# Delta steps of an 11-tile pipeline: another order of the blocks on three engines, a level semaphore split in two, and waits of their own for the masked products

## The chip, the core and the metric

The kernel runs on one core of a Trainium2 chip. That core has a matrix engine (TensorE, PE in the rows, with its weight loads as PEld), a vector engine (VectorE, DVE), an activation engine (ScalarE, ACT), GpSimd (POOL) and SyncE (SP), each with a program of its own that it runs strictly in the order in which it was written. They meet only at semaphores. The metric is the device time of one execution, in microseconds, as the median of the runs.

## The reference, cut to what matters

A vision tower of four layers over 32 images with 37 tokens each (width 256). The last layer is the one at hand: it reads the sum of the third layer's experts, applies a delta-rule attention and a gated MLP, and then a mixture of 64 routed experts with a shared one.

```python
def _delta_scan(q, k, v, beta):
    def step(S, inp):
        q_t, k_t, v_t, b_t = inp
        Sk = jnp.einsum('bij,bj->bi', S, k_t)
        S = S + b_t[:, None, None] * (v_t - Sk)[:, :, None] * k_t[:, None, :]
        o_t = jnp.einsum('bij,bj->bi', S, q_t)
        return (S, o_t)
...
h = h + _L3_attn_ref(_layernorm(h, axis=-1), ...)   # norm, q k v beta, moving average of v, delta scan, MLP
h = h + _L3_ffn_ref(_layernorm(h, axis=-1), ...)    # 64 routed experts, 8 per token, and a shared one
```

The kernel doesn't scan token by token. For a tile of three images (111 tokens) it solves the triangular system that the scan amounts to: the inverse of "one plus a strictly lower matrix" is built by levels, where level 0 comes from masks and each of the levels 1 to 5 takes two pairs of products and one subtraction.

## The kernel before

All of it is hand-written: there is no scheduler, and the order in which blocks are called in one loop per engine is the order of the engine's instructions. The function is `delta_mixture3`. Its first part is a software pipeline over 11 tiles in 15 steps s = 0 to 14 (DVE and ACT start one step earlier, DVE ends one later). In each step five tiles are in work: f = s (front: normalise, project, products), l = s-1 (the levels and the solve), o = s-2 (attention's output, the MLP's up), m = s-3 (the MLP's down, the router's logits), r = s-4 (choice of experts, places, shared expert). A block is left out where its tile does not exist, so steps 4 to 10 are full, 0 to 3 fill and 11 to 14 drain. After the steps a loop over the 64 experts follows; PE enters it when the rows that POOL scattered have been read back.

Blocks that the change and the prediction speak of, with the lines that the rows show:

- PE: `turn_x` (L2814, transposes into bank 1), `project_qkz` (L2824 and L2828), `project_v` (L2834), `turn_ema` (L2842), `turn_qk` (L2850), `products` (L2857: the matrices G and mt into bank 1), `turn_low` (L2862), `level_C` (L2866, L2867), `level_X` (L2871, L2872), `solve` (L2876), `attend` (L2881), `project_o` (L2887), `up` in two halves (L2905), `down` (L2912), `logits` (L2924), `positions` (L2929, L2931), `shared_up` (L2936), `shared_down` (L2945).
- DVE: `add_experts` (L2405 to L2414), `average` (L2430, the moving average), `lower` (L2435 makes the lower matrix, L2436 the masked products mt), `split_levels` (L2440 to L2445), `correct` (L2449, once a level), `add_attention` (L2453), `add_mlp` (L2471 to L2477), `invert` (L2481), `shift` (L2492, L2494), `gate` (L2465, L2467), `choose` (L2499 to L2507), `place` (L2512 to L2522), `add_shared` (L2532).
- ACT: `copy_CX` (L2686, once a level), `copy_v` (L2665), `copy_q` (L2658 to L2660), `roots` (L2670, behind a load of the Sqrt table at L2742 and ahead of one of the Exp table at L2747), `scale_k` (L2674), `copy_qk` (L2682), `scale_bv` (L2678), `copy_U` (L2690).
- POOL: for each tile 8 scatters (L2631) into `slots_x`, in the tiles' order, each tile behind its `idx_ready` (the last instruction of `place`, L2522); after the last of them the experts' rows may be read.

A round of a level goes from PE to ACT to PE to DVE and back: `level_C`, `copy_CX`, `level_X`, `correct`. One semaphore, `XY_ready`, counted both the start of a tile's levels (the end of `split_levels`) and the five `correct`s, so level 1 of tile i waited for 6i + 1. The norms' roots form another chain: `add_mlp` and `mean_square` and `scale_k_beta` write one small tile, a drain on DVE signals `q3_ready`, ACT takes the roots, DVE inverts, and `scale_k`, `rms_norm` and `normalise_rows` follow.

Of the kernel before, what the change touches and what calls it, by code (L numbers as in the profile page):

```python
# [62 lines left out]
LEVELS = 6  # L63
# [2169 lines left out]
def delta_mixture3(nc, M):  # L2233
# [5 lines left out]
    with ExitStack() as ctx:  # L2239
# [55 lines left out]
        low_ready, CT_made, XY_ready = sem("low_ready"), sem("CT_made"), sem("XY_ready")  # L2295
# [48 lines left out]
        with nc.Block(name="delta_mixture3") as block:  # L2344
# [35 lines left out]
            def _(v):  # L2380
# [52 lines left out]
                def lower(i):  # L2433
                    v.wait_ge(G_made, i + 1)
                    stt(low, pG, beta[:, i:i + 1], small(M, "strict"), MUL, MUL).then_inc(low_ready, 1)  # L2435
                    tt(mt[i % 2][:, :], pmt, small(M, "mtm"), MUL)  # L2436
# [102 lines left out]
                for s in range(-1, T + 5):  # L2539
                    f, l, o, m, r = s, s - 1, s - 2, s - 3, s - 4  # L2540
                    if there(m):
# [5 lines left out]
                    if there(r - 1):  # L2547
                        add_shared(r - 1)
                    if there(o):
                        add_attention(o)  # L2550
                    if there(l):
                        correct(l, 2)
                    if there(r):
                        place(r)
                    if there(m):
                        add_mlp(m)
                    if there(f + 1):
                        add_experts(f + 1)
                    if there(l):
                        correct(l, 3)  # L2560
                    if there(o):
                        carry_attention(o)
                    if there(f):
                        scale_k_beta(f)
                    if there(o):
                        mean_square(o)
                    if s < T + 3:
                        v.drain().then_inc(q3_ready, 1)
                    if there(f):
                        average(f)  # L2570
                    if s < T + 3:
                        invert(s)
                    if there(m):
                        normalise_rows(m)
                    if there(o):
                        rms_norm(o)
                    if there(l):
                        correct(l, 4)
                    if there(f + 1):
                        normalise(f + 1)  # L2580
                    if s == -1:
                        fold("norm2", wg, wu)
                        v.drain().then_inc(folded2, 1)
                    if there(r):
                        gate_shared(r)
                    if there(f):
                        lower(f)
                    if there(l):
                        correct(l, 5)
                    if there(m):  # L2590
                        shift(m)
                    if there(f):
                        split_levels(f)
                    if there(o):
                        gate(o, 0)
# [53 lines left out]
            def _(a):  # L2649
# [73 lines left out]
                for s in range(-1, T + 4):  # L2723
                    f, l, o, m, r = s, s - 1, s - 2, s - 3, s - 4
                    if there(r):
                        exponent(r)
                    if there(l):
                        copy_CX(l, 1)
                    if there(f):
                        copy_x(f)  # L2730
                    if there(o):
                        copy_o(o)
                    if there(l):
                        copy_CX(l, 2)
                    if there(o):
                        square_sum(o)
                    if there(f):
                        copy_q(f)
                    if there(l):
                        copy_CX(l, 3)  # L2740
                    if s < T + 3:
                        a.preload_act_table(ACT.Sqrt)  # L2742
                    if there(f):
                        copy_v(f)
                    if s < T + 3:
                        roots(s)
                        a.preload_act_table(ACT.Exp)  # L2747
                    if there(l):
                        copy_CX(l, 4)
                    if there(f):  # L2750
                        scale_k(f)
                    if there(r):
                        tanh_shared(r)
                    if there(f):
                        scale_bv(f)
# [6 lines left out]
                    if there(f):  # L2762
                        copy_qk(f)
# [45 lines left out]
            def _(pe):  # L2809
# [7 lines left out]
                def turn_x(i):  # L2817
                    pe.wait_ge(xn_ready, i + 1)
                    turn(pxT, xn).then_inc(x_turned, 1)

                def project_qkz(i, y):
                    pe.wait_ge(xT_ready, i + 1)
# [8 lines left out]
                def project_v(i):  # L2831
                    for c in range(2):
# [41 lines left out]
                def solve(i):  # L2874
                    pe.wait_ge(XY_ready, 6 * i + LEVELS)
# [74 lines left out]
                for s in range(T + 4):  # L2950
                    f, l, o, m, r = s, s - 1, s - 2, s - 3, s - 4
                    if there(l):
                        level_C(l, 1)
                    if there(f):
                        turn_x(f)
                    if there(o):
                        attend(o)
                    if there(l):
                        level_X(l, 1)
                    if there(o):  # L2960
                        project_o(o)
                    if there(r):
                        positions(r)
                    if there(l):
# [5 lines left out]
                    if there(f):  # L2970
                        project_qkz(f, o)
                    if there(l):
                        level_C(l, 3)
                    if there(f):
                        project_v(f)
                    if there(l):
                        level_X(l, 3)
                    if there(r):
                        shared_up(r)
                    if there(l):  # L2980
                        level_C(l, 4)
                    if there(f):
                        turn_ema(f, m)
                    if there(m):
                        turn_rows(m)
                    if there(o):
                        turn_xn2(o)
                    if there(l):
                        level_X(l, 4)
                    if there(f):  # L2990
                        turn_qk(f, r - 1)
# [4 lines left out]
                    if there(f):  # L2996
                        products(f)
# [6 lines left out]
                    if there(f):  # L3004
                        turn_low(f)
# [201 lines left out]
```

## Time and profile before

| | us |
|---|---|
| median of 3 runs | 1519.23 (1517.93 to 1523.86) |
| the profiled execution | 1514.95 |
| its span, first to last instruction | 1513.1 |
| first to last start of `level_C`, tile 0 to tile 10 | 988.1 to 1232.5 |
| steps 4 to 10, by `level_C` of level 1 | 1055.88 to 1219.11, seven steps |
| last scatter of POOL | 1284.66 |

Times inside the execution are counted from the span's start. A step is taken from one start of level 1 to the next. In the rows of a timeline a line gives the start, the length, the engine, the line of the kernel, and in brackets how long the engine had been idle and what ended that. For waits of PE there are two measures, the idle time of the matmuls and that of the weight loads (PEld), which run ahead of the matmuls.

### The profile page before, as it was taken

To read this page: it belongs to the slowest core of one execution; us is meant where nothing else is said; L and a number is where in the kernel's file an instruction comes from. 1 tells how busy PE (TensorE), PEld (TensorE's weight loads), DVE (VectorE), ACT (ScalarE), POOL (GpSimd) and SP (SyncE) were. 2 spreads that over 40 slices of the span, in tenths; PEclk is the share of its full clock that TensorE was granted. 3 is DMA by queue.
4 is the path that set the end of the run, shared out by engine and by line. 5 is a ranking of instruction groups with operands and counts; after the bars stand their busy time and mean duration, and the time that the engine had idled before them with its cause. 6 is when DMAs were issued, how large, how long until landed. Compare 5 with 4: busy or idle time off the path is not lost. (4 is left out here: it accounts for less than half of the span.)

```text
span 1513.1 us, 21847 instructions
## 1 busy us (share of the span) xinstructions
PE 1211.1 (80%) x7258; PEld 979.3 (65%) x7258; DVE 709.8 (47%) x2019; ACT 559.4 (37%) x1488; POOL 386.6 (26%) x287
## 2 busy tenths in 40 slices
PE   3999984799998589857879829578898985799992
PEld 2888873787887366633346517357777774788882
DVE  3877763011011588833567644435666653222223
ACT  3544441233322244433433424433434431233331
POOL 0000034012212210000000070410275457345552
PEclk9999985899999799967989859869999996899996
DMA  7820014799995810000095124530032123699997
GB/s 232 260 82 1 19 32 113 262 313 301 306 311 170 280 35 1 1 0 0 1 334 164 55 64 143 138 72 11 14 85 63 43 59 80 164 286 295 298 302 176
DMA packets 136806, 210.54 MB, mean 139 GB/s; under 512 B 34678, under 2 KB 108203, under 8 KB 129400
## 3 DMA queue, kind: packets, MB, share of 16 engines
q1 hardware_dynamic: 91430, 171.76, 35.2%
q0 software_dynamic: 40064, 31.94, 11.1%
q10 hardware_dynamic: 5202, 5.45, 1.1%
q8 instruction: 59, 0.97, 0.2%
q14 instruction: 51, 0.42, 0.1%
HBM read 137.98 MB, written 70.83 MB: 138 GB/s over the span
## 5 line engine op out<-in xcount | busy, mean ns | idle before, releaser
L2631 POOL DMA_INDIRECT slots_x<-d_rows,d_idx x88 | 119.3, 1356 | 73.8 <-DVE d_idx L2522 47.5
L2643 POOL DMA_INDIRECT sum<-yT,d_rows x64 | 99.0, 1547 | 104.6 <-ACT yT L2789 101.0
L3030 PE MATMUL bank<-d_eT,d_wgu 128*96 128x128 f32 x1024 | 123.5, 274 | 0.8 <-ACT d_eT L2776 0.8
L1076 PE MATMUL bank<-yT,f_big 128*128 128x128 f32 x832 | 103.1, 284 | 18.8 <-DMA f_b<-in_b 18.1
L3030 PEld LDWEIGHTS bank<-d_eT,d_wgu 128*96 128x96 f32 x1024 | 116.3, 164 | 1.5 <-ACT d_eT L2776 1.4
L1076 PEld LDWEIGHTS bank<-yT,f_big 128*128 128x128 f32 x832 | 98.5, 198 | 28.4 <-DMA f_b<-in_b 27.5
L908 ACT ACTIVATE x<-bank,f_big 128x128 f32<-128x128 f32 x208 | 59.4, 368 | 144.7 <-PE bank L1076 144.7
L754 DVE TENSOR_TENSOR yT<-bank,f_b 128x256 f32<-128x256 f32 x26 | 11.0, 425 | 210.5 <-PE bank L1087 210.5
L2603 DVE TENSOR_TENSOR w_tok<-w_tok,bank 96x256 f32<-96x256 f32 x64 | 26.7, 417 | 154.7 <-ACT w_tok L2783 154.7
L1087 PE MATMUL bank<-f_big,x 128*128 128x256 f32 x416 | 93.9, 379 | 0.0
L805 POOL DMA_INDIRECT h<-yT,f_xe x26 | 40.3, 1550 | 193.2 <-DMA h<-yT,f_xe 155.6
L1087 PEld LDWEIGHTS bank<-f_big,x 128*128 128x128 f32 x416 | 77.1, 190 | 9.4
L2621 POOL DMA_INDIRECT yT<-y,y_rows x22 | 31.9, 1450 | 157.8 <-DVE h L2407 93.4
L3040 PE MATMUL bank<-d_wd,w_tok 96*128 96x256 f32 x256 | 66.0, 379 | 0.5 <-DVE w_tok L2605 0.5
L1920 POOL TENSOR_TENSOR h<-h,small 111x256 f32<-111x256 f32 x11 | 7.7, 703 | 208.0 <-DVE s_xn L1869 208.0
L2783 ACT ACTIVATE w_tok<-bank 96x256 f32<-96x256 f32 x64 | 24.3, 380 | 82.5 <-PE bank L3030 82.5
L2449 DVE TENSOR_TENSOR w_l1f<-w_l1f,bank 111x222 f32<-111x222 f32 x55 | 21.1, 384 | 67.6 <-PE bank L2872 67.6
L772 POOL TENSOR_TENSOR h<-h,f_big 111x256 f32<-111x256 f32 x11 | 7.9, 715 | 172.2 <-DVE f_big L576 137.2
L2905 PE MATMUL bank<-w_l1a,w_l3a 128*128 128x111 f32 x352 | 47.3, 293 | 0.0
L3019 PE MATMUL bank<-small,d_rows 128*128 128x128 f32 x128 | 25.6, 283 | 26.1 <-DMA d_rows<-slots_x 21.1
L3040 PEld LDWEIGHTS bank<-d_wd,w_tok 96*128 96x128 f32 x256 | 43.5, 190 | 4.4 <-DVE w_tok L2605 0.9
L2905 PEld LDWEIGHTS bank<-w_l1a,w_l3a 128*128 128x128 f32 x352 | 45.5, 210 | 0.1
(505 smaller groups left out, 2849.8 us busy)
## 6 DMA issues: line engine op xcount, KB each, us to landing
f_big<-in_w SPq DMA_DIRECT2D x26, 1028.0 KB, 8.6
f_big<-in_w SPq DMA_DIRECT2D x26, 1024.0 KB, 5.8
d_wgu<-in_gu SPq DMA_DIRECT2D x64, 384.0 KB, 5.4
d_wd<-in_down SPq DMA_DIRECT2D x64, 192.0 KB, 6.6
slots<-zero SPq DMA_DIRECT2D x9, 1161.0 KB, 10.4
slots<-zero SPq DMA_DIRECT2D x1, 10368.0 KB, 32.1
slots_x<-zero SPq DMA_DIRECT2D x1, 10272.0 KB, 48.1
d_rows<-slots_x SPq DMA_DIRECT2D x64, 160.5 KB, 4.2
```

The costliest lines, as they stand in the source:

```text
L805: nc.gpsimd.indirect_dma_start(out=hd, out_offset=bass.IndirectOffsetOnAxis(ap=xe[j % NX][:, D + 1:RW].bitcast(I32), axis=0), in_=ye[j % N ...
L908: last = nc.scalar.activation(hid[j % 2][:, c, :], M.bank[UP[j % 2] + half][:, f * 128:(f + 1) * 128], ACT.Gelu, bias=bias[:, c:c + 1])
L1076: last = mm(M.bank[UP[j % 2] + half][:, f * 128:(f + 1) * 128], wj[:, k, c * 128:(c + 1) * 128], xeT[j % 2][:, k, :], start=(k == 0), stop ...
L1087: last = mm(M.bank[Y[j % 2]][:, 0:D], hid[j % 2][:, f, :], wj[:, f, :], start=(f == 0), stop=(f == FC - 1))
L2603: tt(hide[b], sge[b], gu[:, 0:2, :], MUL)
L2621: nc.gpsimd.indirect_dma_start(out=got[i % 4][k][0:n, :], out_offset=None, in_=M.dram["y_2"], in_offset=bass.IndirectOffsetOnAxis(ap=M.y_r ...
L2631: nc.gpsimd.indirect_dma_start(out=M.dram["slots_x"], out_offset=bass.IndirectOffsetOnAxis(ap=idx[:, i, k:k + 1], axis=0), in_=rows[:, i, ...
L2643: nc.gpsimd.indirect_dma_start(out=M.dram[f"sum{e % NY}"], out_offset=bass.IndirectOffsetOnAxis(ap=xe[e % NB][:, D + E3:RW].bitcast(I32), ...
L2905: last = mm(four(pup[half])[:, 2 * j + f, :], w[:, k, n:n + 128], x2T[:, k, :], start=(k == 0), stop=(k == 1))
L3019: last = nc.tensor.transpose(M.bank[EX[b]][:, k * CAP:(k + 1) * CAP], xe[e % NB][:, k * 128:(k + 1) * 128], ident128)
L3030: last = mm(M.bank[EGU[b]][0:FH, f * CAP:(f + 1) * CAP], wgu[e % NB][:, k, f * FH:(f + 1) * FH], eT[b][:, k, :], start=(k == 0), stop=(k = ...
L3040: last = mm(M.bank[EY[b]][:, 0:D], hide[b][:, f, :], wd[e % NB][:, f, :], start=(f == 0), stop=(f == 1))
```

## The change

Four things, all within the steps; nothing is computed differently, and each block keeps its instructions.

- The blocks of a step stand in another order on DVE, ACT and PE.
- `XY_ready` is split: `XY_begun` counts the ends of `split_levels`, `XY_ready` the `correct`s alone.
- `lower` signals `mt_ready` after the masked products, and `turn_x` waits for it; `turn_low` waits for `x2T_ready` of the tile two steps back, and `split_levels` for the last `level_C` of the tile before. These hold the buffers that the old order kept apart by itself.
- The wait for `xT_ready` moves from `project_qkz` to `project_v`, which now comes first.

```diff
                 def split_levels(i):
+                    if i:
+                        v.wait_ge(CX_made, 5 * i)
...
-                    tt(XY[i % 2][:, 1, :], ident, ClT[:, 0, :], SUB).then_inc(XY_ready, 1)
+                    tt(XY[i % 2][:, 1, :], ident, ClT[:, 0, :], SUB).then_inc(XY_begun, 1)
...
                 def turn_x(i):
                     pe.wait_ge(xn_ready, i + 1)
+                    if i:
+                        pe.wait_ge(mt_ready, i)
...
                     pe.wait_ge(low_ready, i + 1)
+                    if i >= 2:
+                        pe.wait_ge(x2T_ready, i - 1)
...
                 def level_C(i, level):
-                    pe.wait_ge(XY_ready, 6 * i + level)
+                    if level == 1:
+                        pe.wait_ge(XY_begun, i + 1)
+                    else:
+                        pe.wait_ge(XY_ready, 5 * i + level - 1)
```

On PE the order in a full step, in block names: before, level_C 1, turn_x, attend, level_X 1, project_o, positions, level_C 2, down, level_X 2, project_qkz, level_C 3, project_v, level_X 3, shared_up, level_C 4, turn_ema, turn_rows, turn_xn2, level_X 4, turn_qk, logits, level_C 5, products, up 0, level_X 5, turn_low, up 1, solve, shared_down. After: attend, turn_x, level_C 1, project_o, project_v, level_X 1, positions, project_qkz, level_C 2, down, level_X 2, level_C 3, level_X 3, shared_up, turn_ema, level_C 4, turn_xn2, turn_qk, turn_rows, level_X 4, products, logits, level_C 5, turn_low, up 0, level_X 5, up 1, solve, shared_down.

PE in a full step, from `down` to the weights of the fourth level, before (the bank is the PSUM bank that is written; L2871 and L2872 are a `level_X`, L2866 and L2867 a `level_C`):

```order
L2912 MATMUL bank7<-w_l3a,w_l2a 111x256 x4
L2871 MATMUL bank0<-w_l2a,w_l1f 111x111
L2872 MATMUL bank0<-w_l2a,w_l1f 111x111
L2824 MATMUL bank1<-w_l3a,w_l0a 111x512 x2
L2828 MATMUL bank3<-d_wz,w_l0a 111x1 x2
L2866 MATMUL bank0<-w_l1f 111x111
L2867 MATMUL bank0<-w_l1f,w_l0a 111x111
L2834 MATMUL bank2<-w_l0a,w_l3a 128x111 x4
L2871 MATMUL bank0<-w_l2a,w_l1f 111x111
L2872 MATMUL bank0<-w_l2a,w_l1f 111x111
L2936 MATMUL bank6<-xT,w_l3f 96x111 x8
```

The same stretch on PE after, where `level_C` is L2876 and L2877, `level_X` L2881 and L2882, `down` L2922, `shared_up` L2946 and `turn_ema` L2847:

```order
L2922 MATMUL bank7<-w_l3a,w_l2a 111x256 x4
L2881 MATMUL bank0<-w_l2a,w_l1f 111x111
L2882 MATMUL bank0<-w_l2a,w_l1f 111x111
L2876 MATMUL bank0<-w_l1f 111x111
L2877 MATMUL bank0<-w_l1f,w_l0a 111x111
L2881 MATMUL bank0<-w_l2a,w_l1f 111x111
L2882 MATMUL bank0<-w_l2a,w_l1f 111x111
L2946 MATMUL bank6<-xT,w_l3f 96x111 x8
L2847 MATMUL bank7<-small,w_l1a 111x128 x2
L2876 MATMUL bank0<-w_l1f 111x111
L2877 MATMUL bank0<-w_l1f,w_l0a 111x111
```

The two projections (L2824, L2828 and L2834) have left the second and third level for the start of the step, and the second `level_X`, the third `level_C` and the third `level_X` now follow each other with nothing in between.

DVE at the end of a step and the start of the next, before (L2449 is `correct`, L2465 and L2467 are `gate`, L2499 begins `choose`):

```order
L2435 SCALAR_TENSOR_TENSOR w_l2a<-bank,d_beta,small 111x111
L2436 TENSOR_TENSOR w_l1f<-bank,small 111x111
L2449 TENSOR_TENSOR w_l1f<-w_l1f,bank 111x222
L2492 TENSOR_REDUCE d_s<-bank 111x1
L2494 TENSOR_SCALAR w_l2a<-bank,d_s 111x64
L2440 TENSOR_TENSOR w_l0a<-w_l2a,small 111x666
L2442 TENSOR_TENSOR w_l1f<-bank,small 111x666
L2444 TENSOR_TENSOR w_l1f<-small,w_l0a 111x111
L2445 TENSOR_TENSOR w_l1f<-small,w_l1f 111x111
L2465 SCALAR_TENSOR_TENSOR w_l2a<-w_l2a,bank 128x222
L2467 SCALAR_TENSOR_TENSOR w_l2a<-w_l2a,bank 128x222
L2465 SCALAR_TENSOR_TENSOR w_l2a<-w_l2a,bank 128x222
```

DVE after, from the end of `split_levels` (`correct` is L2452, `gate` L2468 and L2470, `add_experts` L2406 to L2415, `choose` begins at L2502):

```order
L2447 TENSOR_TENSOR w_l1f<-small,w_l0a 111x111
L2448 TENSOR_TENSOR w_l1f<-small,w_l1f 111x111
L2452 TENSOR_TENSOR w_l1f<-w_l1f,bank 111x222
L2468 SCALAR_TENSOR_TENSOR w_l2a<-w_l2a,bank 128x222
L2470 SCALAR_TENSOR_TENSOR w_l2a<-w_l2a,bank 128x222
L2406 TENSOR_TENSOR yT<-yT 111x256
L2408 TENSOR_TENSOR h<-h,yT 111x256
L2410 BN_STATS d_st6n<-h 111x6
L2412 BN_AGGR d_mvn<-d_st6n 111x2
L2414 TENSOR_SCALAR d_q<-d_mvn 111x1
L2415 TENSOR_SCALAR d_q<-d_mvn 111x1
L2468 SCALAR_TENSOR_TENSOR w_l2a<-w_l2a,bank 128x222
```

The fifth `correct` has moved behind `split_levels`, and the six instructions of `add_experts` stand between the two `gate`s, ahead of `choose`.

PE around `products`, before:

```order
L2850 MATMUL bank4<-small,w_l0a 128x111 x4
L2924 MATMUL bank5<-w_l3f,xT 111x64 x2
L2866 MATMUL bank0<-w_l1f 111x111
L2867 MATMUL bank0<-w_l1f,w_l0a 111x111
L2857 MATMUL bank1<-w_l1a 111x111 x4
L2905 MATMUL bank6<-w_l1a,w_l3a 128x111 x8
L2871 MATMUL bank0<-w_l2a,w_l1f 111x111
L2872 MATMUL bank0<-w_l2a,w_l1f 111x111
L2862 MATMUL bank2<-small,w_l2a 111x111
```

PE around `products` (now L2862), after (`turn_qk` is L2855, `turn_rows` L2817, `logits` L2934, `turn_low` L2869):

```order
L2855 MATMUL bank4<-small,w_l0a 128x111 x4
L2817 MATMUL bank3<-small,d_rows 128x111 x2
L2881 MATMUL bank0<-w_l2a,w_l1f 111x111
L2882 MATMUL bank0<-w_l2a,w_l1f 111x111
L2862 MATMUL bank1<-w_l1a 111x111 x4
L2934 MATMUL bank5<-w_l3f,xT 111x64 x2
L2876 MATMUL bank0<-w_l1f 111x111
L2877 MATMUL bank0<-w_l1f,w_l0a 111x111
L2869 MATMUL bank2<-small,w_l2a 111x111
```

`products` stands one level earlier, and `turn_low` ahead of both halves of `up` instead of between them. On ACT `copy_qk` moves with it, from behind the fifth `copy_CX` to right behind the fourth, and `copy_v` from behind the Sqrt table to behind the first `copy_CX`.

## Rows read from the trace of the kernel before

**Rows 1.** Busy time by stretch: length, busy time of each engine, granted clock, DMA.

```profile
core 0: us, PE busy (x) PEld busy (x) DVE busy (x) ACT busy (x) POOL busy (x), PEclk, DMA share, GB/s
988.06:1055.88 67.82, 56.14 (x323) 44.84 (x323) 28.46 (x92) 26.71 (x71) 8.23 (x6) 0.81 0.14 31
1055.88:1219.11 163.23, 148.81 (x1086) 125.34 (x1086) 104.04 (x384) 69.95 (x196) 81.65 (x60) 1.00 0.22 52
1219.11:1239.80 20.69, 18.45 (x123) 16.11 (x124) 11.16 (x42) 7.23 (x18) 10.11 (x8) 0.92 0.21 50
1024.14:1031.07 6.93, 6.06 (x28) 5.80 (x29) 1.11 (x4) 0.78 (x2) 0.00 (x0) 0.51 0.01 2
```

**Rows 2.** Waits of PE's weight loads, steps 4 to 10: total, times, longest.

```profile
PEld bank L2857 <- ACT w_l1a L2682: 7.3, 7, 1.0
PEld bank L2842 <- DVE w_l1a L2430: 5.3, 7, 0.9
PEld bank L2866 <- DVE w_l1f L2445: 4.4, 8, 1.3
...
PEld bank L2866 <- DVE w_l1f L2449: 2.8, 7, 0.7
PEld bank L2814 <- DVE d_rows L2485: 2.6, 7, 0.5
PEld bank L2924 <- ACT xT L2711: 1.9, 5, 0.4
```

**Rows 3.** The same view, steps 1 to 3.

```profile
PEld bank L2866 <- DVE w_l1f L2445: 4.8, 3, 2.1
...
PEld bank L2857 <- ACT w_l1a L2682: 3.3, 3, 1.1
PEld bank L2842 <- DVE w_l1a L2430: 3.1, 3, 1.0
```

**Rows 4.** Timeline of PE in step 2: two halves of rounds with nothing between.

```profile
1014.49 0.36 PE L2866 MATMUL bank<-w_l1f 111*111 111x111 f32 x2
...
1015.48 0.45 PE L2871 MATMUL bank<-w_l2a,w_l1f 111*111 111x111 f32 x2 [0.43 <-ACT w_l2a L2686]
...
1018.45 1.06 PE L2834 MATMUL bank<-w_l0a,w_l3a 128*128 128x111 f32 x8
1019.36 0.45 PE L2871 MATMUL bank<-w_l2a,w_l1f 111*111 111x111 f32 x2
...
1020.48 0.45 PE L2866 MATMUL bank<-w_l1f 111*111 111x111 f32 x2 [0.48 <-DVE w_l1f L2449]
```

**Rows 5.** Timelines of full steps: DVE and PE, from lower to positions.

```profile
1121.08 0.33 DVE L2435 SCALAR_TENSOR_TENSOR w_l2a<-bank,d_beta,small 111x111 f32<-111x111 f32 x1 [1.71 <-PE bank L2857]
...
1123.56 0.22 DVE L2492 TENSOR_REDUCE d_s<-bank 111x1 f32<-111x64 f32 x1
...
1126.30 0.38 DVE L2465 SCALAR_TENSOR_TENSOR w_l2a<-w_l2a,bank 128x222 f32<-128x222 f32 x1
...
1128.54 0.20 DVE L2504 TENSOR_SCALAR w_l2a<-w_l2a 111x64 f32<-111x64 f32 x1
...
1129.10 0.32 PE L2929 MATMUL bank<-w_l2a,small 111*111 111x64 f32 x2
```

**Rows 6.** Timelines of a full step: add_mlp and add_experts on DVE, the roots on ACT.

```profile
1134.19 0.41 DVE L2471 TENSOR_TENSOR h<-h,bank 111x256 f32<-111x256 f32 x1
...
1135.52 0.42 DVE L2405 TENSOR_TENSOR yT<-yT 111x256 f32<-111x256 f32 x1
...
1137.42 0.38 DVE L2449 TENSOR_TENSOR w_l1f<-w_l1f,bank 111x222 f32<-111x222 f32 x1
...
1138.38 0.21 ACT L2670 ACTIVATE d_root<-d_q 111x5 f32<-111x5 f32 x1 [1.00 <-DVEq L2568]
...
1140.14 0.48 ACT L2674 ACTIVATE w_l0a<-bank,d_inv 111x256 f32<-111x256 f32 x1
```

**Rows 7.** Timeline of POOL: the first scatter of tile 9, in step 13.

```profile
1259.05 1.35 POOL L2631 DMA_INDIRECT slots_x<-d_rows,d_idx  x1 [1.84 <-DVE d_idx L2522]
```

More of the change, by code:

```diff
@@ L2540, in _ @@
                     f, l, o, m, r = s, s - 1, s - 2, s - 3, s - 4
+                    if there(f + 1):
+                        add_experts(f + 1)
                     if there(m):
@@ L2546, in _ @@
                         correct(l, 1)
-                    if there(r - 1):
-                        add_shared(r - 1)
                     if there(o):
                         add_attention(o)
-                    if there(l):
-                        correct(l, 2)
+                    if there(f):
+                        average(f)
                     if there(r):
                         place(r)
[L2555 to L2562, printed above, removed]
                     if there(f):
@@ L2566, in _ @@
                         mean_square(o)
+                    if there(l):
+                        correct(l, 2)
+                    if there(m):
+                        add_mlp(m)
                     if s < T + 3:
                         v.drain().then_inc(q3_ready, 1)
-                    if there(f):
-                        average(f)
+                    if there(r - 1):
+                        add_shared(r - 1)
+                    if there(l):
+                        correct(l, 3)
                     if s < T + 3:
                         invert(s)
+                    if there(o):
+                        rms_norm(o)
                     if there(m):
                         normalise_rows(m)
[L2575 to L2578, printed above, removed]
                     if there(f + 1):
@@ L2593, in _ @@
                         split_levels(f)
+                    if there(l):
+                        correct(l, 5)
                     if there(o):
@@ L2726, in _ @@
                         exponent(r)
+                    if there(o):
+                        copy_o(o)
+                    if there(f):
+                        copy_x(f)
                     if there(l):
@@ L2753, in _ @@
                         tanh_shared(r)
+                    if there(l):
+                        copy_CX(l, 4)
                     if there(f):
-                        scale_bv(f)
+                        copy_qk(f)
                     if there(m):
@@ L2762, in _ @@
                     if there(f):
-                        copy_qk(f)
+                        scale_bv(f)
                     if there(o):
@@ L2979, in _ @@
                         shared_up(r)
+                    if there(f):
+                        turn_ema(f, m)
                     if there(l):
                         level_C(l, 4)
+                    if there(o):
+                        turn_xn2(o)
                     if there(f):
-                        turn_ema(f, m)
+                        turn_qk(f, r - 1)
                     if there(m):
                         turn_rows(m)
-                    if there(o):
-                        turn_xn2(o)
                     if there(l):
@@ L2990, in _ @@
                     if there(f):
-                        turn_qk(f, r - 1)
+                        products(f)
                     if there(m):
@@ L2996, in _ @@
                     if there(f):
-                        products(f)
+                        turn_low(f)
                     if there(o):
@@ L3003, in _ @@
                         level_X(l, 5)
-                    if there(f):
-                        turn_low(f)
                     if there(o):
```

49 lines of the change are left out of this document (22 added, 27 removed).

## The prediction

> **What bounds the kernel now.** I read the busy time by stretch first, then PE's waits, then timelines of single steps. In steps 4 to 10 the seven steps take 163.23 us, 23.3 each, and the matmuls fill 148.81 of that at granted clock 1.00, the full one of the two levels (2.4 GHz); DVE is busy for 104, ACT for 70, POOL for 82 [rows 1]. So a full step is PE's work plus what PE waits for inside it, and the reader is to see how small that second part is. The weight loads' view of it is the better one, since a product starts when its weights are in and a stall shows there whole: its six larger lines sum to 7.3 + 5.3 + 4.4 + 2.8 + 2.6 + 1.9 = 24.3 us, 3.5 a step [rows 2]. Two smaller lines (attention's output, the norm's transposes) stand outside; I expect them to stay. Nothing in this change can take a matmul away, so 3.5 us a step is about the purse.
>
> The Trainium skill, page "Perfetto Trace Analysis", section "Identifying the Most-Contended Engine", says that matmul busy share misleads and that the share of LDWEIGHTS is the measure of headroom. By the trace the loads are busy 125.34 of 163.23 us, which would leave 5.4 us a step instead of the 2.1 that the matmuls leave; the waits, 3.5, lie between the two. What comes of the larger purse is a rival below.
>
> **Waits that go (steps 4 to 10).** (a) `products` waited for `copy_qk`, 7.3 us [rows 2], since that copy stood behind the fifth `copy_CX`. Now `turn_rows` and a `level_X` lie between `turn_qk` and `products`, about 0.65 us of cover against a wait of 1.04, and the copy is no longer behind a level that it does not need. I leave 0.2 a step, between 0 and 0.4: 1.4 for the seven. (b) `turn_ema` waited for the moving average, 5.3. The average now follows `add_attention`, and `copy_v` no longer stands behind the Sqrt table; `shared_up`, which PE does first, is several microseconds later. All of it goes. (c) Level 1 waited for the end of `split_levels`, 4.4. That now runs ahead of the fifth `correct`, and `attend` and `turn_x` stand ahead of level 1. All goes. (d) `level_C` behind a `correct`, 2.8: mostly the fourth level's, which gets `turn_ema` as cover; it goes, and comes back elsewhere, below. (e) The rows' transposes behind the norm, 2.6: `rms_norm` is now first, `turn_xn2` first on PE, `turn_rows` later. It goes. (f) `logits` behind `copy_rows`, 1.9: `products` is now in front. It goes.
>
> **Waits that come.** The second `level_X`, the third `level_C` and the third `level_X` now follow each other bare. Step 2 shows both halves bare: 1014.49 to 1015.48 from `level_C` to `level_X`, 0.99, and 1019.36 to 1020.48 from `level_X` to `level_C`, 1.12 [rows 4]. Of each about 0.45 is PE's own work (four passes), so 0.55 + 0.65 = 1.2 us a step is idle, 8.4 for the seven. This is the largest price, and a sure one.
>
> Second, the chain of the roots. `scale_k` releases `turn_qk`. From the start of the second `level_X` it takes 0.55 for that block, 0.38 for `correct`, 1.33 for `add_mlp` (1134.19 to 1135.52), and 2.24 from the roots to the end of `scale_k` (1138.38 to 1140.62, with the Exp table between) [rows 6]: 4.5, some 4.7 with the hand-overs. PE does meanwhile: 1.12 and 0.99 bare, then a `level_X` 0.45, `shared_up` (16 loads; at the 0.11 of `project_v`'s eight in 0.91 [rows 4] up to 1.8), `turn_ema`, `level_C` and `turn_xn2` together about 0.9: 5.2. It just fits; I leave 0.1 a step, between 0 and 1.0: 0.7.
>
> Third, DVE at the seam of two steps. `add_experts` (1.90, 1135.52 to 1137.42 [rows 6]) now stands between the gates, ahead of `choose`, and PE's `positions` waits for the mask. From `lower` DVE needs 0.5 for itself, 2.74 for `shift` and `split_levels` (1123.56 to 1126.30), 0.38 for the fifth `correct`, 1.90, and 2.44 for the two gates and `choose` up to the mask (1126.30 to 1128.74) [rows 5]: 8.0. PE took 8.0 from there to `positions` before (1121.08 to 1129.10 [rows 5]); less the 0.6 of (c), plus `project_v` 0.91, `logits` and a `level_C` of about 0.45 each, it is 9.2. So 1.2 us of slack covers it; without that cover up to 1.9 a step would be paid.
>
> The new waits themselves I cost at nothing. `mt_ready` is set by `lower`, over 5 us before the next step's `turn_x`. `split_levels` waits for a fifth `level_C` that stands on PE right ahead of the `turn_low` that it waits for anyway. `turn_low` waits for `copy_x2`; behind it stand `up` and the solve, but `turn_xn2` is six blocks earlier. `scale_bv` is moved behind the fifth `copy_CX`; its reader is the second `up`, behind the first.
>
> **The sum.** Steps 4 to 10: 24.3 - 8.4 - 1.4 - 0.7 = 13.8 us, 2.0 a step. Steps 1 to 3: the waits (a), (b), (c) are 3.3 + 3.1 + 4.8 = 11.2 there [rows 3]. Back come the bare rounds, 1.2 a step; `attend` at the head of the step behind `solve` and `copy_U` with no `shared_down` between, about a half round, 0.6; and the roots' chain without `shared_up`, 0.6: 7.2 for three. Net 4.0, between 0 and 8, as part of it runs at the lower clock (0.81 in the mean [rows 1]). Step 0 has nothing to overlap. Step 11 (20.69 us [rows 1]) has no front block; I count it like a full one, 2.0, between 0 and 4. After it POOL bounds: its 8 scatters a tile go in order, and ahead of tile 9 it had waited 1.84, of which 0.3 lies before any scatter [rows 7], so at most 1.5 can still be won; I take 0.5. The last 16 scatters and the experts' loop are untouched and follow as a block. In all 13.8 + 4.0 + 2.0 + 0.5 = 20.3 us.
>
> The profiled execution took 1514.95 us (span 1513.1, 1.85 around it); 1494.6 is left. The median of the runs shown, 1519.23, is 4.3 above that execution, so the forecast is **1499**. Its own range, with the terms' bounds, is 1490 to 1509.
>
> **Rivals.** *The purse is larger.* If the loads' idle time, 163.23 - 125.34 = 37.9 us [rows 1], could be closed but for the 10.5 of new and remaining waits, the seven steps would gain 27.4, the rest 6.5: 1519.2 - 33.9 = 1485. Against it: wide products (512 columns) leave the loader idle with PE at work.
>
> *The gaps only move.* If DVE comes to `add_experts` over 1.2 us later than I put it, `positions` and all behind it wait; at the full 1.9 a step the seven steps' gain falls to 0.5, and 4.0 + 2.0 + 0.5 are left: 1512. For it: a slack of 1.2 made of many terms, and the roots' chain that barely fits, on the same engine.
>
> *The clock falls.* In step 2 PE ran 6.93 us at granted clock 0.51, the lower level of 1.2 GHz, after a stretch of half-microsecond waits in the levels [rows 1, 4]; that costs 3.4 us. The bare rounds bring such waits to every step. One fall in each of ten steps would cost 34 against 20.3: 1533, slower. It decides from six falls on, where the gain is gone. Against it: steps 4 to 10 hold 1.00 with 3.5 us of waits each, and 1.5 would be left. The Trainium skill, "TensorE: Matmul & The Clock Gate", section "A second HAM failure mode: psum-queue depth-cycling", says that frequent short idling between groups can make the clock swing; by that rule this case would hold. In the full steps the trace disagrees (1.00 throughout), in step 2 it agrees.
>
> *The order changes nothing that was waited for*: the same waits under other names, 1519. The listings speak against it, since `copy_qk`, the average and `split_levels` really stand earlier.
>
> **How the numbers follow.** Forecast 0.60, larger purse 0.10, gaps only move 0.18, the clock 0.06, nothing 0.06. A difference of 0.5%, 7.6 us, is about what a measurement can tell, so faster means below 1511.6: all of the first two cases and a third of the third, 0.76. Within 0.5%: 0.18. Slower: 0.06. The range goes from below the larger purse to past the third rival's 1512, 1484 to 1514; the clock, nothing at all and a sliver of the rest lie outside.
>
> **What would show it.** Right: a step of 21 to 21.5 us between starts of level 1 in steps 4 to 10; waits of `products`, `turn_ema` and level 1 near zero; in their place a wait of the third level's `level_C` and `level_X`, near 0.6 each, in every step; POOL's wait ahead of tile 9 shorter. Wrong: a wait of `positions` for the mask, or of `turn_qk` for `scale_k`, over 0.5 a step; a granted clock under 1.00 in the full steps; or steps 1 to 3 no shorter than 67.8 us together.

## The result, and the profile after

Over four runs of each, the changed kernel takes 1497.0 us in the median (1492.9 to 1499.39), the kernel before 1521.55 (1517.93 to 1524.21): a ratio of 0.984, 95% interval 0.980 to 0.987. The profiled execution took 1492.9 with a span of 1491.1, that of before 1514.95 with 1513.1. Forecast were 1499 and a gain of 20.3 us; it is faster, by 22.0 between the two spans and 24.6 between the medians.

By stretch, after (length, busy time of each engine, granted clock, DMA): steps 1 to 3, steps 4 to 10, level 1 of the last tile to `attend`, and one full step. They answer to [rows 1].

```profile
core 0: us, PE busy (x) PEld busy (x) DVE busy (x) ACT busy (x) POOL busy (x), PEclk, DMA share, GB/s
990.21:1052.23 62.02, 53.37 (x327) 43.72 (x328) 30.46 (x100) 27.10 (x70) 9.22 (x7) 0.87 0.09 22
1052.23:1198.85 146.62, 139.95 (x1087) 124.04 (x1086) 104.86 (x381) 72.76 (x196) 81.93 (x60) 1.00 0.25 58
1198.85:1215.41 16.56, 15.29 (x118) 13.56 (x117) 9.46 (x36) 7.43 (x18) 9.89 (x8) 1.00 0.24 57
1094.12:1115.07 20.95, 20.00 (x157) 17.72 (x156) 15.74 (x58) 10.40 (x28) 17.06 (x13) 1.00 0.35 88
```

A full step is 20.95 us where it was 23.3; the last of the seven, with less in it, is 20.77. From level 1 of step 4 to that of step 11 it is 146.44 instead of 163.23.

Where a row of before names L2866 and L2871, those of after name L2876 and L2877 (`level_C`), L2881 and L2882 (`level_X`); `products` is L2862, `copy_qk` L2685, `correct` L2452, `copy_CX` L2689. The waits of the weight loads in steps 4 to 10 (total, times, longest), the larger ones in full but for PE's own issuing:

```profile
PEld bank L2876 <- DVE w_l1f L2452: 4.6, 7, 0.7
PEld bank L2881 <- ACT w_l2a L2689: 4.3, 7, 0.6
...
PEld bank L2862 <- ACT w_l1a L2685: 1.5, 7, 0.2
```

Of the 24.3 us of [rows 2], `turn_ema`, level 1, the rows' transposes and `logits` wait for nothing any more, and `products` waits 1.5 instead of 7.3. The first two lines are the new bare half rounds, once a step. On the timelines of one step of after they look so (PE, and between them the two instructions on which the forecast's other two worries hung: `scale_k` on ACT, the mask on DVE):

```profile
1095.27 0.43 DVE L2507 TENSOR_SCALAR w_l2a<-w_l2a 111x64 f32<-111x64 f32 x1
...
1096.75 0.32 PE L2939 MATMUL bank<-w_l2a,small 111*111 111x64 f32 x2
...
1101.37 0.36 PE L2881 MATMUL bank<-w_l2a,w_l1f 111*111 111x111 f32 x2
...
1102.40 0.45 PE L2876 MATMUL bank<-w_l1f 111*111 111x111 f32 x2 [0.48 <-DVE w_l1f L2452]
...
1103.47 0.45 PE L2881 MATMUL bank<-w_l2a,w_l1f 111*111 111x111 f32 x2 [0.43 <-ACT w_l2a L2689]
...
1105.26 0.48 ACT L2677 ACTIVATE w_l0a<-bank,d_inv 111x256 f32<-111x256 f32 x1
...
1106.28 0.54 PE L2855 MATMUL bank<-small,w_l0a 111*128 111x111 f32 x4
```

From the second `level_X` to the third `level_C` 1.03, from there to the third `level_X` 1.07: the two halves of [rows 4] at the size they had there (1.12 and 0.99). `scale_k` ends at 1105.74, 0.54 before `turn_qk` starts; the mask is there at 1095.70, 1.05 before `positions`. So neither makes PE wait. In the other full steps the first is the same (0.53 or 0.54). The second is smallest here, where the mask's instruction took 0.43 us; in the five other steps from 4 to 9 it is 1.26 to 1.41, and in the step behind this one that instruction took 0.20.

### The profile page after: what moved, and what is told of

It reads as the page before. It is cut to its first block and busy times, and to the rows that moved or that the text cites. A ratio compares the mean times of both kernels' runs of the same rounds, so it can differ in the third digit from the quotient of the medians.

```text
span 1491.1 us, 21866 instructions
## 1 busy us (share of the span) xinstructions
PE 1201.1 (81%) x7258; PEld 976.6 (65%) x7258; DVE 709.8 (48%) x2019; ACT 563.8 (38%) x1488; POOL 387.9 (26%) x287
## 5 line engine op out<-in xcount | busy, mean ns | idle before, releaser
L2786 ACT ACTIVATE w_tok<-bank 96x256 f32<-96x256 f32 x64 | 24.3, 380 | 85.4 <-PE bank L3038 85.4
L3027 PE MATMUL bank<-small,d_rows 128*128 128x128 f32 x128 | 26.1, 287 | 25.7 <-DMA d_rows<-slots_x 20.3
L343 PE MATMUL bank<-xT,f_big 111*111 111x48 f32 (+1 forms) x396 | 44.4, 269 | 0.0
L343 PEld LDWEIGHTS bank<-xT,f_big 111*111 111x111 f32 (+1 forms) x396 | 43.6, 189 | 0.8 <-ACT f_big L334 0.2
```

The costliest lines, as they stand in the source:

```text
L343: last = nc.tensor.matmul(M.bank[bank][0:P, 3 * g * dv:(3 * g + k) * dv], pm[0:k * L, g, s * P:(s + 1) * P], vm[0:k * L, s, 3 * g * dv:(3 ...
```

## The experiments

The whole time of one execution is too coarse for them: in kernels whose stages ahead of the delta steps are the same, the first `level_C` starts between 988 and 1020 us from the span's start. A full step, by contrast, mostly repeats to 0.01 us (20.94 or 20.95 in after). So the step is the measure, 20.95 in after. In the rows below a kernel has the line numbers of after, unless something else is said. The diffs leave out the lines `if there(...)` ahead of the blocks, and `...` stands for blocks that stay.

**One part undone: the place of `products`.**

```diff
@@ ACT
-      copy_qk(f)
       copy_rows(m)
       copy_x2(o)
       copy_CX(l, 5)
+      copy_qk(f)
@@ PE
-      products(f)
       logits(m)
       level_C(l, 5)
-      turn_low(f)
+      products(f)
...
       level_X(l, 5)
+      turn_low(f)
```

> The changed kernel with three blocks back at their old places: copy_qk on ScalarE behind the fifth copy_CX, products on PE behind logits and the fifth level_C, turn_low behind the fifth level_X. The theory of the prediction (a wait that goes in (a) comes back): products waits for copy_qk again, 0.8 us a step more than the 0.2 that the changed kernel shows, so a full step of 21.7 to 22.0 us instead of 20.95, and 5 to 7 us in the seven full steps. Rival (the wait was not worth its length, since PE would wait for something else meanwhile): the step stays within 0.2 us of 20.95.

The step was 22.34, 1.39 longer. Waits in its seven full steps:

```profile
PEld bank L2862 <- ACT w_l1a L2685: 7.3, 7, 1.0
...
PEld bank L2934 <- ACT xT L2714: 1.5, 7, 0.2
PEld bank L2886 <- DVE w_l1f L2452: 1.1, 7, 0.2
```

The wait of `products` is the 7.3 of [rows 2] to the digit, so that term was sized right: 5.8 us of it are what the new place gives. The step pays more than that, and is longer than the 22.0 expected at most, because `logits` and the solve lose their cover as well, 0.2 each. These waits make 1.2 of the 1.39; the other 0.2 is not accounted for.

**One part undone: `split_levels` ahead of the fifth `correct`, and `attend` and `turn_x` ahead of level 1.**

```diff
@@ DVE
       lower(f)
+      correct(l, 5)
       shift(m)
       split_levels(f)
-      correct(l, 5)
@@ PE
+      level_C(l, 1)
       attend(o)
       turn_x(f)
-      level_C(l, 1)
```

> The changed kernel with the fifth correct again ahead of shift and split_levels on VectorE, and the first level_C again at the head of PE's step. Theory of the seam (VectorE's work from there to the mask has about 1.05 us of slack in the changed kernel, 1095.70 to 1096.75): split_levels and all behind it, the mask included, come some 2.75 us later, since correct waits for the fifth level_X; positions then waits about 1.7 us a step, with a wait of 0.4 to 0.5 at the first level_C as a part of it, and a full step takes 22.5 to 22.7. Rival (only the wait (c) of the prediction comes back): 0.6 us a step at the first level_C, a step of 21.5.

The step was 22.32 in five of the seven (one 22.96, the last 21.73), 0.2 below the range of the theory and 0.8 above the rival. The three lines that are new against after:

```profile
PEld bank L2876 <- DVE w_l1f L2448: 5.2, 8, 1.4
...
PEld bank L2939 <- DVE w_l2a L2507: 3.7, 6, 1.1
...
PEld bank L2897 <- ACT w_l1a L2697: 3.2, 7, 0.5
```

Level 1 waits for the end of `split_levels` (L2448) again, `positions` for the mask, `project_o` for `copy_o`. Put back alone, this pair of moves costs as much a step as that of `products`, 1.37.

**One part undone: `add_experts` between `add_mlp` and the roots' drain, where it was.**

```diff
@@ DVE
-      add_experts(f + 1)
       gate(m, 1)
...
       add_mlp(m)
+      add_experts(f + 1)
       v.drain().then_inc(q3_ready, 1)
```

> The changed kernel with add_experts again behind add_mlp, ahead of the drain that releases the roots. Theory of the roots' chain (0.5 us of slack between scale_k and turn_qk in the changed kernel): the chain comes 1.9 us later, turn_qk waits 1.4 us a step, a full step takes 22.3. Rival (the place of add_experts matters at the seam alone): 20.95 or less.

The step was 22.4, 1.5 longer: the roots' theory. `add_experts` puts 1.90 [rows 6] into the roots' chain, of which after had 0.54 to spare; that leaves 1.36 to pay.

```profile
PEld bank L2876 <- DVE w_l1f L2452: 9.5, 13, 1.2
...
PEld bank L2855 <- ACT w_l0a L2677: 2.2, 4, 0.8
```

The larger part shows as a wait of `level_C` for `correct`, since DVE's `correct` stands behind the same blocks; 2.2 more as `turn_qk` waiting for `scale_k`. The prediction had not counted this move among the gains, and of the three it costs most when it is put back.

The three prices can't be added up: 1.39, 1.37 and 1.5 make 4.2 a step, and the whole change gave 2.4. Each part, put back alone into the new order, also uncovers waits that the others had covered.

**One part undone: the moving average behind the roots' drain.**

```diff
@@ DVE
       add_attention(o)
-      average(f)
...
       v.drain().then_inc(q3_ready, 1)
+      average(f)
       add_shared(r - 1)
```

> The changed kernel with the moving average again behind the drain that releases the roots. The prediction put the whole gain of (b), 0.76 us a step, to the average's place: by that, turn_ema waits again and a full step takes 21.7. Rival (it is the place of turn_ema behind shared_up, and project_v's early one, that took the wait away): no wait comes back, 20.95 to 21.05.

Nothing is lost but 0.1 to 0.2 in two steps (21.03 and 21.15); the other five are as in after. So the sooner average on DVE isn't needed for `turn_ema`'s 5.3 us to go; whether it would do alone is not shown. What the change does besides is that `project_v` stands sooner on PE, `copy_v` ahead of the Sqrt table on ACT and `turn_ema` right behind `shared_up`; which of these does it was not taken apart. Nor were the moves behind (d), (e) and (f) undone one by one: that those waits are gone is read from the waits of after alone.

**A filler for the bare half: `shared_up` between the second `level_X` and the third `level_C`.**

```diff
@@ PE
       level_X(l, 2)
+      shared_up(r)
       level_C(l, 3)
       level_X(l, 3)
-      shared_up(r)
```

> The changed kernel with shared_up moved on PE from behind the third level_X to between the second level_X and the third level_C, so that one of the two bare halves is filled. Theory that the bare halves are plainly lost time: 0.65 us a step less, a step of 20.3. Rival, the roots' chain (on ScalarE the roots stand behind the third copy_CX, which now comes 1.0 us later, and turn_qk had only 0.5 us of slack): the time goes to turn_qk's wait for scale_k, and a step takes 20.9 to 21.1.

20.88 to 21.09, no gain. PE in the step that begins at 1123.04:

```profile
1132.20 0.36 PE L2876 MATMUL bank<-w_l1f 111*111 111x111 f32 x2
...
1133.19 0.45 PE L2881 MATMUL bank<-w_l2a,w_l1f 111*111 111x111 f32 x2 [0.44 <-ACT w_l2a L2689]
...
1134.31 0.45 PE L2876 MATMUL bank<-w_l1f 111*111 111x111 f32 x2 [0.26 <-DVE w_l1f L2452]
...
1135.10 0.58 PE L2855 MATMUL bank<-small,w_l0a 111*128 111x111 f32 x4
```

The third `level_C` comes without a wait, but `shared_up` had been the cover of the fourth, which now waits 0.26; and `turn_qk` starts 0.08 after `scale_k` ends (1134.55 and 0.47 long). The filler only moved the gap, up to the point where the roots' chain holds the step.

**How much slack the seam has: two or five more `bn_stats` on DVE behind `add_experts`.**

```diff
@@ DVE, in add_experts
       ts(q3[:, 4:5], mvn[:, 1:2], 1.0 + 1e-6, 1e-11, MUL, ADD)
+      for j in range(5):
+          nc.vector.bn_stats(extra[:, j, :], tile(M.h, i))
```

> The changed kernel with two more instructions of bn_stats (0.35 to 0.43 us each) behind add_experts on VectorE, into a buffer that nobody reads. Theory of the seam with 1.05 us of slack to the mask: 0.75 to 0.85 us fits in, the step stays 20.95 to 21.05. Rival (no slack, VectorE bounds the seam): 21.7.

> The same with five more, 1.8 to 2.1 us. Theory of the seam: the slack of 1.05 is used up, positions waits for the mask 0.8 to 1.1 us a step, a full step takes 21.7 to 22.0. Rival (VectorE catches up, it waits for PE later in each step anyway, and positions is not bounded by it): 20.95 to 21.2.

The first of the two has range(2). With it the step stays 20.95. With five, 1.73 us in that trace, it is 21.32 to 21.34 in four of the six steps that have them, and 21.62 and 21.81 in two in which DVE stood idle for another 0.21 and 0.43 ahead of them, without a cause that the profile shows. The new wait is that of `positions` for the mask (L2942 and L2510 in that kernel):

```profile
PEld bank L2942 <- DVE w_l2a L2510: 2.6, 6, 0.8
```

1.73 less 0.38 is a slack of 1.35 us; the prediction had put it at 1.2. It agrees with the 1.26 to 1.41 of most steps of after. The forecast of 21.7 to 22.0 was too long in four of the six because it took the 1.05 of the tightest step for all.

**Step 0 alone in the old order.**

```diff
@@ PE
       project_o(o)
-      if there(f):
+      if 0 < f < T:
           project_v(f)
...
       project_qkz(f, o)
+      if f == 0:
+          project_v(f)
```

with `copy_v` and `average` of tile 0 moved back in the same way.

> The changed kernel with step 0 alone in the old order: project_qkz ahead of project_v on PE, copy_q ahead of copy_v on ScalarE, the average behind the roots' drain. Theory (project_v in front delays the roots' chain, which is all that step 0 waits for): the first level_C starts about 2 us earlier, near 988.2 instead of 990.2, and the last scatter too. Rival (the step's delay came from the clock's phase or is made up later): no difference over 0.5 us at the last scatter.

From `turn_x` of tile 0 to the first `level_C` it took 16.42 us, against 17.47 in after and 15.20 in before: 1.05 sooner, half of the 2 expected. The 1.05 are kept up to the first scatter of tile 9 on POOL (260.58 us after that `turn_x`, 261.75 in after). At the last scatter they are gone (286.7 against 287.0), but one gap of 1.6 us in POOL's own issuing among the last sixteen scatters, 0.7 at most in after, explains that. Here it is after that stands out: the same gap is 1.1 to 3.6 us long in all thirteen other traces, before among them, so it isn't tied to step 0. The rival came out right at the last scatter for another reason than its own.

**Both halves filled.** `shared_up`'s sixteen matmuls are cut in two, eight into each bare half.

```diff
@@ PE
       level_X(l, 2)
+      shared_up(r, 0)
       level_C(l, 3)
+      shared_up(r, 1)
       level_X(l, 3)
-      shared_up(r)
```

> From after: the sixteen matmuls of shared_up are cut in two halves, eight between the second level_X and the third level_C, eight between that and the third level_X, so that neither half round is bare. Theory that the chain of the roots is the next bound: add_mlp, the two table loads' worth of ScalarE and scale_k still end some 4.75 us after the start of the second level_X, so turn_qk starts about where it did (4.9 after it in the changed kernel), and what the rounds give comes back as waits of turn_xn2 for rms_norm and of turn_qk for scale_k: step 20.85 to 20.95. Rival, the bare rounds cost their 0.9 a step whatever follows: step 20.0 to 20.2.

The step was 20.52, 0.43 shorter, between the two. Waits in its full steps, and then, on the timelines of one of them, the second `level_X`, `scale_k` and `turn_qk`:

```profile
PEld bank L2876 <- DVE w_l1f L2452: 3.4, 7, 0.7
PEld bank L2855 <- ACT w_l0a L2677: 2.0, 6, 0.3
```

```profile
1103.38 0.36 PE L2881 MATMUL bank<-w_l2a,w_l1f 111*111 111x111 f32 x2
...
1107.27 0.47 ACT L2677 ACTIVATE w_l0a<-bank,d_inv 111x256 f32<-111x256 f32 x1
...
1107.80 0.60 PE L2855 MATMUL bank<-small,w_l0a 111*128 111x111 f32 x4
```

Both bare halves are closed (what `level_C` still waits is the fourth's, which has lost `shared_up` as its cover), and `turn_qk` now waits for `scale_k`: the chain is the bound, as the theory had it. Counted from the start of the step, `scale_k` ends at 11.6 us as it does in after; `turn_qk` has come forward from 12.15 to 11.67, by nearly all of its 0.54 of slack. Its number was wrong, since I had anchored it on the kernel with the whole `shared_up` in one half: there `scale_k` ended 4.74 after the second `level_X`, here 4.36.

**The chain shortened as well**, in two stages. First `scale_k` ahead of the load of the Exp table, `invert` and `rms_norm` ahead of the third `correct`, `turn_xn2` ahead of the fourth `level_C`; then also `tanh_shared` behind `copy_qk` and `gate_shared` behind the fourth `correct`.

```diff
@@ ACT
       roots(s)
+      scale_k(f)
       a.preload_act_table(ACT.Exp)
-      scale_k(f)
@@ DVE
-      correct(l, 3)
       invert(s)
       rms_norm(o)
+      correct(l, 3)
@@ PE
+      turn_xn2(o)
       level_C(l, 4)
-      turn_xn2(o)
```

> The same, and the chain is shortened: scale_k stands ahead of the load of the Exp table instead of behind it, invert and rms_norm stand ahead of the third correct, turn_xn2 ahead of the fourth level_C. scale_k then ends some 1.3 us sooner. Theory that ScalarE's table load is the bound behind the chain: the fourth copy_CX now stands behind that load and tanh_shared, so the fourth level_X starts about 5.4 us after the second instead of 5.48: step 20.8 to 20.9, with a wait of the fourth level_X for its copy. Rival, the chain through scale_k alone held the step: 20.2 to 20.4.

> The same, and tanh_shared stands behind copy_qk instead of ahead of the fourth copy_CX, gate_shared behind the fourth correct. Both copies come 0.25 us sooner: step 20.4 to 20.6 if ScalarE's order is the bound, unchanged against the kernel without this last move if not. Whole time some 3 to 5 us under the changed kernel's, if the step is 0.4 shorter in some eight steps: ratio to the kernel before about 0.981.

Mostly 20.72, just under the range of the theory, then mostly 20.94 to 21.3: both slower than without them. In the first of the two, `scale_k` is no longer waited for. In its place (its line numbers are one higher) `turn_xn2` waits for `rms_norm` and the fourth `level_X` for its copy, which stands behind the table load:

```profile
PEld bank L2818 <- DVE w_l1a L2491: 4.5, 7, 0.9
PEld bank L2882 <- ACT w_l2a L2689: 4.5, 7, 0.7
```

The forecast of 20.4 to 20.6 for the second fell: `turn_xn2`, moved forward by me, waits as long (5.0), and `turn_low` waits for `lower` (2.5), which `gate_shared` delays. By its whole time the second has a ratio to before of 0.982, interval 0.978 to 0.986, where about 0.981 was expected: with a step as long as that of after, that number says little about the step.

**The version that was best by its step**, timed.

> The kernel whose step was 20.52 us, timed against the kernel before. If nothing behind the last scatter takes it back, the seven full steps give 3.0 us beyond the changed kernel: ratio to before some 0.002 below the changed kernel's 0.984, so 0.980 to 0.983; if the loop over the experts takes it back, 0.984 as before. Between these a ratio with an interval of 0.004 to either side will hardly tell; the step itself is expected at 20.5 again.

The step was 20.52 in all six steps from 4 to 9. The median is 1493.69 us (six runs), the ratio to before 0.980, interval 0.975 to 0.984. That overlaps with the changed kernel's 0.980 to 0.987: by the whole time the two can't be told apart. By the steps 4 to 10 it is 143.45 against 146.44, 3.0 us.

## Why the prediction was right, point by point

**Steps 4 to 10** (forecast -13.8, measured -16.8, 2.4 a step; at 20.95 the step lies just under the 21 to 21.5 named as a sign). The mechanism held: the waits of `turn_ema`, level 1, the rows and `logits` went whole, `products` kept 1.5 where 1.4 was forecast, and the bare rounds came at 8.9 where 8.4 was forecast. Two terms were mis-sized. The two smaller wait lines that I expected to stay (attention's output 1.2, the norm's transposes 0.9) went too; and the 0.7 for the roots' chain never came, with 0.54 us to spare in the step shown. By the waits the gain is 24.3 + 2.1 - 10.4 = 16.0; the other 0.8 lies in what is too small for that view's larger lines. For (b) the result was right, but of the two moves that the prediction gives as its reason, the average's was not needed; `copy_v`'s was not tested alone.

**The seam** was right, and narrow: 1.35 us of slack against the 1.2 forecast. The rival *the gaps only move* had named the right place, but the slack covered it. It is paid as soon as the fifth `correct` and level 1 stand as before (+1.37 a step, with `positions` waiting for the mask), or five idle instructions are put in (+0.38). `add_experts` at its old place costs its 1.5 at the roots' chain instead.

**Steps 1 to 3** (forecast -4.0, measured 67.82 to 62.02, -5.8; within its 0 to 8). By the weight loads' view all waits but PE's own issuing went from 18.8 to 15.2 us, 3.6, which is about the 4.0 of the forecast. But half of the 5.8 is step 1, 22.33 to 19.43, where they stayed as they were (8.3 and 8.4). I had counted waits there and left the clock as it was. The two stretches of before and of after:

```profile
988.06:1010.39 22.33, 17.16 (x75) 12.05 (x75) 7.62 (x24) 7.67 (x19) 2.75 (x2) 0.65 0.33 71
```

```profile
990.21:1009.64 19.43, 14.99 (x80) 11.08 (x81) 9.12 (x30) 7.50 (x18) 3.54 (x3) 0.84 0.19 44
```

The granted clock, a mean over both levels, rose from 0.65 to 0.84, and PE's busy time fell by 2.2 us of the step's 2.9. The term that was mis-sized here is the clock's, which had no place in the sum. Over all fourteen traces step 1 goes with the order: a clock of 0.57 to 0.65 in before and with `products` or `add_experts` put back, 0.75 to 0.86 in the other eleven.

**Step 0** (forecast 0, measured +2.3) is the step that failed: "nothing to overlap" was taken to mean that the order costs nothing there, but order counts all the more where nothing covers. PE's timelines, before and then after:

```profile
973.90 3.21 PE L2824 MATMUL bank<-w_l3a,w_l0a 128*111 128x512 f32 x4 [0.43 <-ACT w_l0a L2652]
...
982.17 0.60 PE L2850 MATMUL bank<-small,w_l0a 111*128 111x111 f32 x4 [0.71 <-ACT w_l0a L2674]
```

```profile
973.78 2.04 PE L2839 MATMUL bank<-w_l0a,w_l3a 128*128 128x111 f32 x8 [0.43 <-ACT w_l0a L2655]
975.62 3.62 PE L2828 MATMUL bank<-w_l3a,w_l0a 128*111 128x512 f32 x4
...
983.90 1.00 PE L2855 MATMUL bank<-small,w_l0a 111*128 111x111 f32 x4 [3.56 <-ACT w_l0a L2677]
```

`project_v` in front puts `project_qkz` back by 1.8 us (from 1.04 to 2.88 after the `turn_x`), and the chain to `scale_k` and `turn_qk` (L2850, L2855) hangs on it. The old order gives 1.05 of the 2.3 back. The rest is the clock (0.72 in that stretch before, 0.60 in after and in the kernel with the old step 0): of the 1.22 us by which that kernel's stretch is longer than before's, 0.81 lie in `project_qkz` (4.18 us at 0.50, against 3.37 at 0.62) and 0.40 between the starts of `turn_qk` and `products` (1.62 at 0.50, against 1.22 at 0.95). Why the clock is lower there stays open.

**Step 11 and the tail** (forecast -2.0 and -0.5, measured -3.95 and -0.55, to `attend` and from there to the last scatter). The tail's number is as forecast, but mainly by luck: the 0.5 stood for POOL's wait ahead of tile 9, which went only from 1.84 to 1.67, and most of the rest is the gap in POOL's issuing two scatters later (1.12 before, 0.73 after). In step 11 I had taken a full step's 2.0; most of the rest is the clock again. Before had two stretches there with part of the time at the lower level, in which one half of `up` took 3.25 us instead of 1.95:

```profile
1229.11:1234.11 5.00, 3.83 (x24) 3.34 (x24) 2.45 (x8) 2.91 (x7) 4.05 (x3) 0.83 0.31 62
1234.11:1239.80 5.69, 5.69 (x41) 5.46 (x41) 2.13 (x7) 1.24 (x4) 4.71 (x4) 0.85 0.32 79
```

```profile
1233.23 3.25 PE L2905 MATMUL bank<-w_l1a,w_l3a 128*128 128x111 f32 x16
```

After holds 1.00 there, and so do its twelve variants; of before there is one trace. *The clock falls* was therefore wrong in sign for steps 1 and 11, and in the full steps nothing fell. That shorter waits are the cause is not shown: in step 1 the clock rose with waits as long as before, and in step 2 they nearly halved and the clock stayed. Step 2 before, and then steps 2 and 3 after:

```profile
1010.39:1034.35 23.96, 20.66 (x118) 17.53 (x118) 8.86 (x29) 9.36 (x25) 2.74 (x2) 0.78 0.04 10
```

```profile
1009.64:1032.24 22.60, 20.29 (x119) 17.52 (x118) 9.60 (x31) 9.61 (x25) 3.04 (x3) 0.77 0.04 11
1032.24:1052.23 19.99, 18.08 (x133) 15.12 (x132) 11.75 (x39) 9.99 (x27) 2.65 (x3) 1.00 0.05 12
```

The Trainium skill, "TensorE: Matmul & The Clock Gate", section "A second HAM failure mode: psum-queue depth-cycling", which stood behind this rival, tells of another kernel in which frequent short idling of PE between groups of matmuls made the clock swing. Read as a rule for the bare rounds, it fails here: steps 3 to 11 all have them, and the trace of after shows 1.00 in each. In steps 1 and 2, which have them too, the clock is lower, but so it was before (0.65 and 0.78).

**The sum.** From `turn_x` of tile 0 to the last scatter: -16.8 - 5.8 + 2.3 - 3.95 - 0.55 = -24.8, against -20.3 forecast. From the last scatter to the end of the span it is 231.4 us after and 228.4 before, so the spans differ by only 22.0. That this is so near the 20.3 is partly luck: the terms of the sum were together 6.8 too small, and step 0's 2.3 and these 3.0, neither of which was in the sum, took most of that back. The 3.0 can't be laid on the change: all kernels here run the same code from there on, and it took 228.1 to 234.5, with no tie to when it began.

**The larger purse** did not come: 2.4 us a step, 2.8 with both halves filled, out of 5.4. But the matmuls' 2.1 a step was not the limit either. PE's busy time fell from 148.81 to 139.95 with the same matmuls, so what counts as busy is not a fixed amount of work: a matmul of `turn_ema`, for one, took 317 ns in the mean before, behind its wait, and 273 after. The Trainium skill, "Perfetto Trace Analysis", section "Identifying the Most-Contended Engine", says that the busy share of matmuls is no good measure of how near PE is to its limit, and names the share of LDWEIGHTS and the rate of arithmetic (MFU) in its place. In its first half the trace agrees: here the matmuls' share left 2.1 a step, and 2.4 and 2.8 were won.

## What to carry to other kernels

In hand-ordered engine programs, sum the waits by the weight loads' view, write down beside each wait that is removed what its cover was for before, and find the slack of each chain that remains, from the rows of several steps or with idle instructions put into it: here 0.54 us in the roots' chain and about 1.35 us at the seam decided whether a move paid. What a move is worth depends on the others: the parts undone one by one cost more than the whole change gave. A filler put into one gap is the cover taken from another, so split it rather than move it. And look at the first step of a pipeline on its own, since nothing there hides a new order.

## What the runs showed of the hardware

A `tensor_scalar` of 256 columns on DVE, from SBUF to SBUF, takes 0.35 to 0.41 us, and in some places up to 0.95. The long ones, from 0.5 us up, all end just behind an indirect transfer's instruction on POOL, mostly a scatter. In the step shown above (DVE, then POOL):

```profile
1104.73 0.36 DVE L2491 TENSOR_SCALAR w_l1a<-x,d_inv 111x256 f32<-111x256 f32 x1
1105.00 0.83 DVE L2488 TENSOR_SCALAR d_rows<-h,d_mv,d_inv 111x256 f32<-111x256 f32 x1
...
1104.39 1.35 POOL L2634 DMA_INDIRECT slots_x<-d_rows,d_idx  x1 [0.30 <-issue]
```

The first starts 0.34 us after the scatter's instruction and is short; the second starts 0.61 after it and ends at 1105.83, 0.09 after POOL's 1105.74. In all fourteen traces, all that start within 0.46 us of the scatter's start are short, and all that start between 0.50 and 1.03 after it end 0.08 to 0.10 us after its end (in after seven, of the 35 from 1040 us on). The Trainium skill, "SBUF — State Buffer", section "Who interferes with whom", says that a `tensor_scalar` can run in a mode that takes a pair of ports shared with GpSimd, and that the one that comes second is blocked for the other's whole instruction. The waiting until the end agrees with the rows. The first part of the scatter's instruction doesn't hold DVE up, though, which the section doesn't say. No run here took the scatters away, so the cause is inferred from the times alone.
